# Table stage of a two-layer graph kernel: first and last columns copied by ScalarE from block 15 on, VectorE's chunk table in 15 short steps, tiles turned two at a time

### What is the reference?

```python
h = relu(layernorm(x))                                   # x: 3750 nodes x 256
x = x + gat(h)       # 120000 edges, 8 relations, 4 heads of 64
h = relu(layernorm(x))
x = x + rgcn(h)

# gat: feat_all[r] = h @ conv_weights[r]      (a table of 3750 x 8 rows)
#      e = leaky_relu(el[src] + er[dst]);  alpha = softmax of e over the edges into dst
#      out[dst] = sum(alpha * feat_all[type, src]) + bias
# rgcn: W[r] = sum_b comp[r, b] * basis[b];  agg[dst] = sum(h[src] @ W[type])
#      layernorm(gelu(agg + h @ loop_w + bias + h)) * gamma + beta
```

### What does the change do?

ScalarE copies banks 0 and 4 (`outer_columns`) from block EASED = 15 on, and VectorE no longer does. ScalarE's sign sums move behind `relu` and `root`. VectorE's chunk table is cut by more `yield`s into 15 short steps, one per block; `localize` and the types of the edges stand earlier in it, and parts of `units_first` come behind the copies of turned tiles (`move_tiles`). TensorE turns the tiles of two chunks at a time, in blocks 25 to 28, in the whole of bank 5. `bkc` is transposed a block later, its second form at the end of the last block. GpSimd computes two more relations ahead of its fetches, and SP's second `w1d` store comes behind block 28.

```diff
-TURN = 23
+TURN = 25
+EASED = 15
...
+        VISITS = KT // 2
...
-                if b in (24, 26):
-                    c = (b - 24) // 2
+                if b in (24, 28):
+                    c = (b - 24) // 4
                     sp.wait_ge(s_w1p, c + 1)
...
-            relation_weights(1, range(5))
+            relation_weights(1, range(7))
...
-            relation_weights(1, range(5, NREL))
+            relation_weights(1, range(7, NREL))
...
-            pool.wait_ge(s_kt, KT)
+            pool.wait_ge(s_kt, VISITS)
...
+            def move_tiles(v):
+
+                dv.wait_ge(s_pt, v + 1)
+                dv.wait_ge(*o.last(2))
+                dv.tensor_copy(DL[:, 256 * v:256 * v + 256], PB[5][:, 0:256]).then_inc(*o.of())
+                dv.wait_ge(*o.last(2))
+                dv.tensor_copy(KI[:, 256 * v:256 * v + 256], PB[5][:, 256:512]).then_inc(*o.of(s_kt))
+                dv.wait_ge(*o.last())
...
                 dv.scalar_tensor_tensor(bse[:, :], bse[:, :], -128.0, rst[:, :], ALU.mult, ALU.add).then_inc(*o.of())
-                yield
                 kb = kid[:, :].unsqueeze(2).to_broadcast([128, KT, NB])
...
                 dv.tensor_tensor(u830, t830[:, :, :], over_chunks(prm), ALU.mult).then_inc(*o.of())
+                yield
...
             for b in range(NB):
-                first_columns(b)
+                if b < EASED:
+                    first_columns(b)
...
-                if b >= ND:
+                if ND <= b < EASED:
                     last_columns(b)
...
             masks()
+            dv.wait_ge(s_tl, NB)
...
+            def outer_columns(b, j):
+
+                s = b % 2
+                ac.wait_ge(s_mm, product_no(b, j))
+                if j == 0:
+                    ac.wait_ge(d_tab[s], stores(b))
+                    ac.activation(STF[:, s, 0:CW], PB[0][:, 0:CW], ACT.Copy).then_inc(*o.of(s_e0))
+                    return
+                n = NREL * ROW0 - 4 * CW
+                ac.activation(STF[:, s, 4 * CW:NREL * ROW0], PB[4][:, 0:n], ACT.Copy).then_inc(*o.of())
+                ac.activation(ERB[:, 32 * b:32 * b + 32], PB[4][:, n:n + 32], ACT.Copy).then_inc(*o.of(s_tl))
+
             for b in range(NB):
+                if b >= EASED:
+                    outer_columns(b, 0)
                 columns(b, 1)
                 if b and b + 1 < NB:
                     upper(b + 1)
                 columns(b, 2)
                 columns(b, 3)
...
+                if b >= EASED:
+                    outer_columns(b, 4)
...
-                if b == CUTS + 3:
+                if b == CUTS + 4:
                     pe.wait_ge(s_bkc, 1)
...
-                if b == CUTS + 6:
-                    pe.wait_ge(s_bkc, 2)
-                    pe.transpose(PB[5][0:KT, 384:512], bkc[:, :], ident[:, :]).then_inc(s_bt, 1)
-                for t in () if b < TURN else (b - TURN,) if b + 1 < NB else range(b - TURN, KT):
+                if 0 <= b - TURN < VISITS:
+                    v = b - TURN
...
+                if b == NB - 1:
+                    pe.wait_ge(s_bkc, 2)
+                    pe.wait_ge(s_kt, VISITS)
+                    pe.transpose(PB[5][0:KT, 384:512], bkc[:, :], ident[:, :]).then_inc(s_bt, 1)
```

More of the change, by code:

```diff
@@ L999, in units_first @@
                 yield
+                localize()
+                yield
+                types_of_edges()
+                yield
+                move_tiles(0)
                 on(dv.scalar_tensor_tensor(off1[:, :], kid[:, :], 128.0, off1[:, :], ALU.mult, ALU.add))
@@ L1008, in units_first @@
                 on(dv.tensor_tensor(t61, t61, over_chunks(blk61), ALU.mult))
+                yield
+                move_tiles(2)
                 on(dv.tensor_reduce(lo1[:, :], t61, AX, ALU.add))
@@ L1012, in units_first, with localize, types_of_edges @@
                 yield
+                move_tiles(3)
+                yield
                 dv.wait_ge(s_bt, 2)
+                dv.wait_ge(*o.last())
                 on(dv.tensor_scalar(unit_at[:, 0:64], PB[5][0:KT, 384:512:2], float(ROW0), None, ALU.mult))
                 on(dv.tensor_scalar(unit_at[:, 64:64 + G], PB[5][0:KT, 384:384 + G], float(ROW0), None, ALU.mult))
+            def localize():
+                dv.wait_ge(d_off, 16 * 2 * KT)
+                dv.wait_ge(*o.last(2))
+                dv.tensor_tensor(TL[:, :, :], TD[:, :, :], lo[:, :].unsqueeze(2).to_broadcast([128, KT, 128]),
+                                 ALU.subtract).then_inc(*o.of(s_loc))
+                dv.wait_ge(*o.last())
+                dv.tensor_copy(TLB[:, :, :], TL[:, :, :]).then_inc(*o.of(s_loc))
+            def types_of_edges():
+                dv.tensor_copy(TI, TK[:, :, :]).then_inc(*o.of())
+                dv.wait_ge(*o.last())
+                dv.tensor_scalar(TI, TI, 7, None, ALU.bitwise_and).then_inc(*o.of())
+                dv.wait_ge(*o.last())
+                dv.tensor_copy(TYB[:, :, :], TI).then_inc(*o.of(s_loc))
+            def move_tiles(v):
+                dv.wait_ge(s_pt, v + 1)
+                dv.wait_ge(*o.last(2))
+                dv.tensor_copy(DL[:, 256 * v:256 * v + 256], PB[5][:, 0:256]).then_inc(*o.of())
+                dv.wait_ge(*o.last(2))
+                dv.tensor_copy(KI[:, 256 * v:256 * v + 256], PB[5][:, 256:512]).then_inc(*o.of(s_kt))
+                dv.wait_ge(*o.last())
             def ranks():
@@ L1648, in _ @@
                 columns(b, 3)
-                if ND <= b < ND + 10:
-                    if b == ND:
-                        ac.wait_ge(s_fr, 8)
-                        ac.wait_ge(s_key, 3)
-                    for k in (1 + 2 * (b - ND), 2 + 2 * (b - ND)):
-                        ac.wait_ge(*o.last(2))
-                        ac.activation(OHZ[0:ER, 4800 + EC * (1 - k % 2):5760 + EC * (1 - k % 2)], JN, ACT.Sign, bias=inc[0:ER, k:k + 1], scale=-1.0,
-                                      accum_out=cnp[0:ER, k:k + 1]).then_inc(*o.of(s_sg if k == SIGNS - 1 else None))
+                if b >= EASED:
+                    outer_columns(b, 4)
                 if b == 0:
@@ L1668, in _ @@
                     root(b + 3, b + 6, 3 + (b - 3) // 3)
+                if ND <= b < ND + 10:
+                    if b == ND:
+                        ac.wait_ge(s_fr, 8)
+                        ac.wait_ge(s_key, 3)
+                    for k in (1 + 2 * (b - ND), 2 + 2 * (b - ND)):
+                        ac.wait_ge(*o.last(2))
+                        ac.activation(OHZ[0:ER, 4800 + EC * (1 - k % 2):5760 + EC * (1 - k % 2)], JN, ACT.Sign, bias=inc[0:ER, k:k + 1], scale=-1.0,
+                                      accum_out=cnp[0:ER, k:k + 1]).then_inc(*o.of(s_sg if k == SIGNS - 1 else None))
             def turned(g):
```

49 lines of the change are left out of this document (19 added, 30 removed).

### What did one profiled run look like?

One profiled execution on the slowest core, in us unless ns is written; L12 is line 12 of the kernel. 1 busy time (PEld: TensorE's weight loads), 2 busy tenths in 40 slices (PEclk: granted clock), 3 DMA queues, 4 the chain that ended last, 5 costly groups with the idle time before them and its releaser, 6 DMA issues.

```text
span 3432.1 us, 26416 instructions
## 1 busy us (share of the span) xinstructions
PE 1960.6 (57%) x8092; PEld 1402.3 (41%) x8092; DVE 1538.5 (45%) x3220; ACT 667.0 (19%) x1202; POOL 2024.5 (59%) x2138
## 2 busy tenths in 40 slices
PE   7873536666665666566575772544544434554445
PEld 6772324444443444344453441333333322333334
DVE  6763546555655555455565540222332322323324
ACT  4423122333332323233323120000000000000001
POOL 6736555655555555555655527666666666666663
PEclk9985667788787878787787895666666766666667
DMA  8455334444443444444443333233333333333332
GB/s 229 158 189 174 103 98 119 128 132 130 131 136 111 138 122 128 120 129 120 135 133 112 97 129 104 84 93 93 98 98 92 97 92 100 96 95 98 97 92 70
DMA packets 168505, 403.12 MB, mean 117 GB/s; under 512 B 49741, under 2 KB 75820, under 8 KB 160682
## 3 DMA queue, kind: packets, MB, share of 16 engines
q0 software_dynamic: 95312, 261.58, 28.1%
q1 hardware_dynamic: 73050, 139.85, 11.8%
HBM read 325.41 MB, written 75.86 MB: 117 GB/s over the span
## 4 chain that ended last, share of the span: by engine, by line
PE 36%; another core or an unknown queue 28%; DVE 19%; issue 13%; ACT 1%; DVEq 1%; POOL 1%; DMA 0%; ACTq 0%; POOLq 0%
PE PB L1844 20%; PE PB L1955 6%; DVE ACC L1328 5%; DVE Z L1356 5%; PE PB L1796 4%; PE PB L1919 3%; DVE OHZ L1538 2%; DVE ERM L1337 1%; DVE OHZ L1346 1%; PE PB L1960 1%; POOL Z L841 1%; PE PB L1903 1%; DVEq L1315 0%; PE PB L1958 0%
## 5 line engine op out<-in xcount | busy, mean ns | idle before, releaser
L841 POOL DMA_INDIRECT Z<-tab,KI x1963 | 1868.2, 952 | 1260.0 <-issue 560.2
L1844 PE MATMUL PB<-Z,OHZ 128*128 128x260 f32 (+1 forms) x3926 | 1190.0, 459 | 808.0 <-issue 522.9
L1844 PEld LDWEIGHTS PB<-Z,OHZ 128*128 128x128 f32 x3926 | 861.5, 229 | 1085.3 <-issue 668.6
L1328 DVE TENSOR_TENSOR ACC<-ACC,PB 128x260 f32 (+1 forms) x997 | 421.4, 423 | 1493.4 <-remote 1031.1
L1919 PE MATMUL PB<-pick,ERM 128*128 128x16 f32 (+1 forms) x504 | 113.3, 375 | 476.2 <-DVE ERM L1337 440.4
L1919 PEld LDWEIGHTS PB<-pick,ERM 128*128 128x128 f32 (+1 forms) x504 | 109.9, 330 | 489.9 <-DVE ERM L1337 452.8
L1356 DVE TENSOR_TENSOR Z<-Z,PB 128x2048 f32<-128x2048 f32 (+1 forms) x125 | 283.9, 2271 | 0.0
L1955 PE MATMUL PB<-w,ht 128*128 128x512 f32 x480 | 271.5, 729 | 1.8 <-ACT ht L1714 1.8
L1776 ACT ACTIVATE ACC<-ACC 128x256 f32<-128x256 f32 x30 | 10.4, 406 | 857.2 <-DVE ACC L1328 857.2
L1955 PEld LDWEIGHTS PB<-w,ht 128*128 128x128 f32 x480 | 112.2, 241 | 139.0 <-issue 136.4
L1796 PE MATMUL PB<-wh,hx 128*128 128x424 f32 (+1 forms) x500 | 152.2, 375 | 20.7 <-DVE hx L933 15.7
(11 more groups left out here) (333 smaller groups left out, 1498.4 us busy)
## 6 DMA issues: line engine op xcount, KB each, us to landing
OHZ<-dlt SPq DMA_DIRECT2D x31, 1024.0 KB
Z<-tab,KI POOLq DMA_INDIRECT x1963
tab<-st SPq DMA_DIRECT2D x120, 256.0 KB
tab<-Z SPq DMA_DIRECT2D x24, 1040.0 KB, 4.3
TD<-typ SPq DMA_DIRECT2D x31, 256.0 KB
tab<-Z SPq DMA_DIRECT2D x5, 1024.0 KB, 8.1
xn<-xb SPq DMA_DIRECT2D x30, 128.0 KB
X<-xn SPq DMA_DIRECT2D x6, 640.0 KB
```

Of the source, the lines that this page charges most:

```text
L841: pool.indirect_dma_start(to, None, tab, at).then_inc(d_fe[g % 2][part(g, k) * layer], 16)
L1328: dv.tensor_tensor(a, a, bank(done + i)[:, 0:width], ALU.add).wait_op(*previous, "sem-ge").then_inc(*o.of(s_add))
L1844: last = pe.matmul(p, OH[:, slot, k + i, :], rows_, start=(i == 0), stop=(i == n - 1))
```

### How long did it take before?

| | |
|---|---|
| median of 3 runs | 2796.43 us (2791.49 to 2800.01) |
| span of the profiled execution | 3432.1 us |
| busy in it: PE / DVE / ACT / POOL | 1960.6 / 1538.5 / 667.0 / 2024.5 us |
| table stage in it, to GpSimd's first table fetch | 0 to 245.9 us |
| mean granted TensorE clock in it | 0.735 |

### Faster or slower?

The kernel now needs 0.75% less time.

The changed kernel takes 2775.51 us (median of four runs, 2774.64 to 2777.42), the kernel before, beside it, 2797.57. The medians differ by 22.1 us. The ratio is 0.9925, 95% interval 0.9913 to 0.9937, which is 21 us faster, between 17.6 and 24.3. The prediction said 2777, 19.2 us faster.

What follows compares the result with a forecast made beforehand. GpSimd's indirect DMAs (2428.4 us) bound the kernel, so its start, the table stage's end, counts. 6.5 + 21.1 - 7.6 - 0.8 = 19.2 us off 2796.4 gives 2777, range 2766 to 2788.

Steps and rivals of the forecast that it cites:

- Part 1: Blocks 5 to 14: ScalarE's sign sums behind relu and root save 6.5 us, between 4.0 and 7.5.
- Part 2: Blocks 15 to 29: copies moved to ScalarE and VectorE's short steps save 21.1 us of the table stage.
- the one stop: End of block 19: TensorE stands 3.3 us for bkc, plus 1.8 us of slow clock; 5.4 with two small transposes.
- The engine that got the copies: ScalarE, blocks 16 to 29: some 1.2 us more per block, costed at nothing as long as TensorE covers it.
- Minus 7.6 for the stall: Block 19: VectorE's unexplained 7.87 us stand taken as absent from ordinary executions, so 7.6 us come off the gain.
- Part 3: Stage end: w1d's second store moved from block 26 to 28 costs 0.8 us, at most 4.
- The sum: 6.5 + 21.1 - 7.6 - 0.8 = 19.2 us off the median, giving 2777; 26.8 us against the profiled span.
- A: Rival: block 19's 7.87 us stall is in every execution, or TensorE's stop is short; 2770 us, chance 0.16.
- B: Rival: new waits take a part, such as one 7.9 us stall meeting ScalarE; 2785 us, chance 0.18.
- C: Rival: ScalarE's in-order hand-over costs 1.2 us in each of 15 blocks; 2795 us, no change, chance 0.11.
- D: Rival: VectorE's localize (block 24) waits for GpSimd's late gathers and delays block 26's operand; 2806 us, slower, chance 0.05.
- the rule under D: GpSimd and VectorE share an SBUF read port; if that doubled GpSimd's two relations, gathers come 2 us late, 2779.

Runs made afterwards that it cites:

- the second profile: The kernel before, unchanged, profiled again: span 2797.5 us, ratio 0.9998 (0.9989 to 1.0007).
- both balanced kernels: The change with VectorE's steps recut, bkc transposed after block 21, GpSimd's relations back behind the gathers: 2768.03 us; the same with w1d's second store behind block 27: 2770.05 us.
- w1d store at 26: The change with SP's second w1d store back behind block 26 instead of 28: ratio 0.9922 against the kernel before.
- bkc one block later: The change with bkc and blc transposed at the end of block 20 instead of 19, VectorE's reading one step later: 2771.19 us, ratio 0.9910.
- short steps only: The change with the copies of first and last columns left on VectorE in all blocks: ratio 0.9947 against the kernel before.
- fetch delayed: The change with 100 small clearings of a dead tile on GpSimd before its first table fetch: 2792.79 us, ratio 0.9989.
- the kernel with the sums alone: The kernel before with only ScalarE's sign sums moved behind relu and root: ratio 0.9971.
- the three with ScalarE's copies and long steps: Sums behind relu, VectorE's old long steps, ScalarE copying from block 15 both column groups (0.9928), first only (0.9949) or last only (0.9939).

### Why was the prediction right, step by step?

- **What bounds the kernel.** Right. GpSimd's start sets the time: over 30 us of starts the rest of the span stays at 2551.6 to 2556.4 us (the table).
- **Part 1, the sums.** Flip of block 6 predicted near 62.8, it is 62.15; block 7 at 67.4, it is 66.75; block 16 at 122.3, it is 121.0. The term of 6.5 us was a little small: 7.05 by block 15, and 9.6 at the first table fetch in the kernel that has only this, with 8 (5 to 11) in the times. I gave it nothing behind block 15; there the long waits for VectorE became shorter too.
- **Part 2, the blocks from 15 on.** The place and the mechanism of the one stop were right, its size was not. I said 3.3 us of standing and 1.8 of slow clock; it was 6.08 and 1.5 (3.85 less 2.39). The mis-sized terms are two steps of VectorE (its timeline in the profile after):

```profile
141.21 0.16 DVE L897 SCALAR_TENSOR_TENSOR nmr<-mv,rs 128x3 f32<-128x3 f32 x1
141.41 0.62 DVE L1154 TENSOR_SCALAR nbf<-rct 128x30 f32<-128x30 f32 x1
...
143.36 0.58 DVE L1165 TENSOR_TENSOR bse<-inc,nch 128x30 f32<-128x30 f32 x1
...
146.08 0.56 DVE L1181 TENSOR_TENSOR OHZ<-t,prm 128x240 f32<-128x240 f32 x1
146.57 0.41 DVE L930 TENSOR_SCALAR H<-PB 128x256 int32<-128x256 int32 x1
...
148.09 0.82 DVE L1184 TENSOR_TENSOR t<-t,bse 128x240 f32<-128x240 f32 x1
...
151.63 0.17 DVE L1202 TENSOR_SCALAR bkc<-bk 128x8 f32<-128x8 f32 x1
```

  The step of block 18 takes 5.2 us (141.41 to 146.57) where I had 3.2, and the step that ends with `bkc` takes 3.7 (148.09 to 151.80) where I had 2.7. The start of the first, 1.9 us into the block, was right (1.8). The two add 3.0, and the stop is 2.8 longer than said. I had taken the durations from the profile of before, where GpSimd idled for 16.64 us beside these very instructions and they took 0.18 and 0.41 us. In the change GpSimd computes all through both steps (its timeline, at two of the long instructions above):

```profile
143.12 0.77 POOL L807 TENSOR_TENSOR Z<-Z,ACC 128x256 f32<-128x256 f32 x1
...
147.93 0.72 POOL L807 TENSOR_TENSOR Z<-Z,ACC 128x256 f32<-128x256 f32 x1
```

  The 21 instructions of the two steps sum to 5.35 us before and to 8.28 here, 2.9 more, which is the missing 3.0. So what the prediction put at nothing was what GpSimd's two further relations do to VectorE. Against this, block 16 started 1.3 us earlier than said. Blocks 16 to 29 took 94.4 us where I had 92.4. The stage ended at 215.4 against 214.8: errors of 2.0 and 1.3 us took most of each other away, which is luck.
- **The engine that got the copies.** Costed at nothing, and right: ScalarE is busy 48.6 of 94.4 us (below), and TensorE waits for no copy.

```profile
120.98:215.40 94.42, 88.02 (x468) 84.12 (x466) 58.39 (x164) 48.55 (x115) 50.52 (x54) 0.96 0.52 197
```

- **Minus 7.6 for the stall.** This is the step that failed in size. The stall was no part of the second profile, and by the times no part of ordinary executions, as I took it. But the second profile is 4.0 us ahead at the end of the stage, not 7.6, and only 3.5 of them are the stall's. It had put off the flip of block 21 by 9.4 us and then taken the place of two later waits (3.72 and 1.59 us became 1.03 and 0.48). A stall's length can't be taken off a sum; what counts is by how much the last event of the stage moves.
- **Part 3.** Plus 0.8, it is 0.9, and the first table fetch came 10.1 us behind the start of block 29 (209.56 to 219.70), as predicted.
- **The sum.** 26.2 us between the two profiles that I compared, where I had said 26.8; less 4.0 it is 22.2 against 22.1 measured. Mine was 19.2 since I took off too much. The range held the time with room. The gain of 22.1 is 2.9 more than the forecast: 3.6 too much taken off for the stall, less 0.6 by which the stage gained less than said. The time itself is only 1.5 off since the kernel before measured 1.1 more this time (2797.57).
- **The rivals.** A (the stall is real, 2770) is out by the second profile. B (a new stall) did not appear. C (a hand-over in each block) is out: flips 6.00 us apart. D did not come: localize had its edges, even with TensorE 6 us earlier. The last of the sixteen gathers started at 175.21, about where I had them (174). GpSimd's instructions in the stage were no longer than before: L804 below, against 1006 ns for the same line before.

```profile
L804 POOL TENSOR_SCALAR ACC<-Z,cmp 128x256 f32<-128x256 f32 x48 | 47.1, 981 | 4.6
```

  So the rule under D held on the other engine than I had priced: I asked what sharing would do to GpSimd's gathers, and it is VectorE's steps that grew, by 2.9 us, and with them the stop for `bkc`. The Trainium skill (Perfetto Trace Analysis, Optimizing Scalar/DVE Operations) has the two share an SBUF read port. This trace agrees in that a VectorE instruction of 128 x 240 took 0.82 us beside GpSimd's work and 0.41 without it. That it is the port no run here shows.

### What carries over to other kernels?

Read when an engine may take up a piece of work, not only how long it takes: here a copy that must wait for the block's last product kept VectorE from its table for 14 us in seven blocks, and handing both copies to an idle engine won 10 us where their own time in the waits was 5. When work is cut into steps, size each step by summing its instructions at the durations it will have beside what the other engines will then do, and not at those of a stretch in which GpSimd idled. Put no transpose at the end of the very block in which its input is made; the next block costs nothing. Take the start of the engine that bounds the rest as the metric of a stage. For a microsecond or less compare one stretch of it, from a fixed event to that start: the last flip to the first fetch told apart 0.9 us twice here, which the times of 2775 us can't.

### What did the runs show of the hardware?

**A profile can be long by itself.** Two profiles of one kernel differed by 635 us (3432.1 and 2797.5) while the medians of its unprofiled runs were 2796.43 and 2798.22. GpSimd's fetches were equally long in both (1868.2 and 1862.8 us busy). What differed was the idle time ahead of them, 1260.0 us against 670.9. In the first profile 401.5 us of it end with TensorE's matmuls (L1844, L1919), and 221.1 are put down to another core or an unknown queue; in the second these are 5.8 and 0. What disturbed the first execution stays open. I had expected a profile to be long or not by the kernel, not by the execution.

**VectorE beside GpSimd.** The 21 instructions from `nbf` to `bkc`, of equal shapes in every kernel, sum to 5.35 us in both profiles of before and to 5.46 in both balanced kernels, where GpSimd computes nothing beside them. Where it computes beside all or nearly all of them they sum to 8.28, 8.30 and 8.33 (the change, w1d store at 26, bkc one block later), 7.03 (short steps only) and 7.33 (fetch delayed). In the kernel with the sums alone and in the three with ScalarE's copies and long steps GpSimd still computes beside the first seven only: these grow, by 0.5 to 0.9 us, and the others take 0.41 and 0.17 as before. Sums over 240 elements (TENSOR_REDUCE) took 0.40 us in all thirteen profiles.

**TensorE's clock after an idle time.** Behind 1.06, 1.54 and 1.83 us of idling the matmuls of 424 columns took 0.43 and then 0.35 us, and so they did behind 2.50 us, up to the flip, at a granted clock of 1.00 (2.4 GHz). Behind 2.68, 3.69 and 7.79 us they took 0.69 and 0.56 from the first, and behind 6.08 us 0.70 and 0.56, at a granted clock of 0.50 (1.2 GHz) for most of a half block. Behind 2.55, 3.02 and 3.72 us the first three or four ran at the upper level and the rest of the half block at the lower. So the length of the wait alone doesn't tell when the clock falls. But the waits up to 1.83 us never cost anything behind them, and a wait cut from 2.68 to 1.54 us was worth 2.7 and not 1.1.
